# Output bias moved from VectorE into TensorE's accumulation, first and second FFN reordered at their seams, and TensorE fed with zeros in the opening

**Profile.** The page is one execution under the profiler, slowest core; times in us unless marked ns, Lnnn a source line. Parts: engine busy times, 40 slices in busy tenths (PEclk is TensorE's granted clock), DMA queues, the critical chain, the costliest instruction groups (busy, mean ns, idle before and its releaser), DMA issues.

```text
span 800.1 us, 17729 instructions; the slowest of 8 cores (793.7 to 800.1 us)
## 1 busy us (share of the span) xinstructions
PE 703.7 (88%) x5552; PEld 426.4 (53%) x5552; DVE 605.9 (76%) x1198; ACT 361.3 (45%) x667; POOL 306.1 (38%) x360
## 2 busy tenths in 40 slices
PE   1699999999999888979788989898868699999997
PEld 0484455556567555546364646464544355666553
DVE  3872988898865477979688987987698867778774
ACT  3444154323435565656466755565435332322331
POOL 3410132211220294959779695969340001110010
PEclk9899999999999989999899999999789899999999
DMA  9997389888893367869597887685769676334322
GB/s 179 204 165 124 93 249 191 180 171 159 149 179 109 54 119 159 173 126 199 112 177 142 183 161 153 139 182 129 184 122 199 145 165 188 100 110 132 108 61 95
DMA packets 207498, 119.36 MB, mean 149 GB/s; under 512 B 175152, under 2 KB 190000, under 8 KB 207408
## 3 DMA queue, kind: packets, MB, share of 16 engines
q1 hardware_dynamic: 191392, 103.30, 55.3%
q0 software_dynamic: 16016, 14.94, 14.5%
HBM read 57.40 MB, written 32.77 MB: 113 GB/s over the span
## 4 chain that ended last, share of the span: by engine, by line
PE 44%; DVE 20%; issue 12%; DMA 8%; POOL 7%; ACT 4%; SPq 3%; DVEq 1%; ACTq 0%; POOLq 0%
PE psum L1103 9%; PE psum L1115 8%; PE psum L1127 7%; PE psum L1149 6%; PE psum L1159 6%; DMA atfm<-attm 4%; PE psum L1141 4%; DVE psum L864 3%; DVE nmx L972 3%; POOL rt L333 2%; PE psum L1190 2%; ACT P L692 2%; DVE P L981 2%; SPq L486 2%; POOL qT L348 2%
## 5 line engine op out<-in xcount | busy, mean ns | idle before, releaser
L692 ACT ACTIVATE P<-psum,nmx 128x384 bf16<-128x384 f32 x272 | 135.9, 586 | 132.6 <-DVE nmx L972 132.6
L272 POOL TENSOR_SCALAR mv<-mv 128x1 f32<-128x1 f32 x53 | 13.9, 263 | 360.5 <-DVE mv L785 258.6
L972 DVE TENSOR_REDUCE nmx<-psum 128x2 f32<-128x768 f32 x136 | 123.3, 947 | 18.0 <-PE psum L1190 17.8
L330 POOL TENSOR_TENSOR rt<-raw,cosr 128x512 f16<-128x512 f16 x60 | 75.4, 1257 | 68.9 <-ACT raw L665 61.6
L981 DVE TENSOR_TENSOR P<-P,masks 128x1024 bf16<-128x1024 bf16 x68 | 67.8, 997 | 23.4 <-ACT P L692 23.1
L1159 PE MATMUL psum<-wo,atfm 128*128 128x512 f16 x272 | 70.6, 419 | 14.1 <-DMA atfm<-attm 14.1
L333 POOL TENSOR_TENSOR rt<-raw,sinr 128x512 f16<-128x512 f16 x60 | 79.6, 1327 | 0.0
L1141 PE MATMUL psum<-wqv,l2f 128*128 128x512 f16 x288 | 68.2, 391 | 11.6 <-ACT vaug L678 11.6
L665 ACT ACTIVATE raw<-psum,qkb_sb 128x256 f16<-128x256 f32 (+1 forms) x144 | 59.0, 484 | 24.7 <-PE psum L1149 17.8
L1127 PE MATMUL psum<-wv,kfa 128*128 128x512 f16 x288 | 65.0, 386 | 4.5 <-DVE kfa L857 4.5
L1103 PE MATMUL psum<-xka,wk 128*128 128x256 f16 x576 | 68.2, 282 | 0.3 <-issue 0.3
(11 more groups left out here) (91 smaller groups left out, 1036.9 us busy)
## 6 DMA issues: line engine op xcount, KB each, us to landing
xa<-x SPq DMA_DIRECT2D x18, 512.0 KB, 10.0
x<-xa SPq DMA_DIRECT2D x17, 512.0 KB, 6.4
xp<-x SPq DMA_DIRECT2D x17, 512.0 KB, 4.2
x<-xp SPq DMA_DIRECT2D x17, 512.0 KB, 3.6
xc<-x SPq DMA_DIRECT2D x16, 512.0 KB, 4.8
out<-xc SPq DMA_DIRECT2D x15, 512.0 KB, 2.6
ln<-l2t SPq DMA_DIRECT2D x18, 256.0 KB, 8.3
wk<-wk POOLq DMA_DIRECT2D x4, 512.0 KB, 21.2
```

The lines of the kernel that those rows point to most:

```text
L330: g.tensor_tensor(AP(rt[0], ofs, tok(1)), AP(src, ofs, tok(1)), AP(cosr, 256 * tab + ofs, [[512, 128], [0, 2], [1, 128 * n]]), ALU.mult)
L692: a.activation(P[n % 2][:, 384 * j:384 * (j + 1)], pb[j][:, 0:384], AF.Exp, bias=nmx[:, i:i + 1]).then_inc(S[f"ev{j}"], 1)
L972: v.tensor_reduce(nmx[:, 4 * (n % 2) + 2 * b:4 * (n % 2) + 2 * b + 2], AP(psum, 1024 * b, [[4096, 128], [512, 2], [1, 384]]), AX.X, ALU.ma ...
```

**Timings so far.**

| what | value |
|---|---|
| time, median of 2 runs | 805.0 us (802.39 to 807.62) |
| time of the profiled execution | 801.69 us |
| its span on the slowest core (core 2) | 800.1 us (cores: 793.7 to 800.1) |
| PE busy | 703.7 us, 88% |
| DVE busy | 605.9 us, 76% |
| ACT busy | 361.3 us, 45% |
| POOL busy | 306.1 us, 38% |
| PE busy in 0 to 40 us | 14.9 us |
| PE busy in 40 to 100 us | 60.0 us |
| PE / DVE / POOL busy in 400 to 500 us (attention) | 90.3 / 83.2 / 75.1 us |
| PE / DVE busy in 600 to 640 us (attention with second FFN) | 29.7 / 34.1 us |
| chain that ended last | PE 44%, DVE 20%, issue 12%, DMA 8%, POOL 7% |

**Reference program.**

```
x = x + 0.5 * ffn(layernorm(x), W_r, W_k, W_v, mu_r, mu_k)
x = x + attn(layernorm(x), Wqkv, Wqkv_bias, Wo, Wo_bias, rope)
x = x + 0.5 * ffn(layernorm(x), W_r, W_k, W_v, mu_r, mu_k)

def ffn(x, ...):                      # x: (4, 4096, 1024)
    x_prev = x shifted by one position (zeros in front)
    xr = mu_r * x + (1 - mu_r) * x_prev
    xk = mu_k * x + (1 - mu_k) * x_prev
    return sigmoid(xr @ W_r.T) * (square(relu(xk @ W_k.T)) @ W_v.T)

def attn(x, ...):                     # 16 heads of 64, window 128 to each side
    q, k, v = split(x @ Wqkv + Wqkv_bias); q, k = rope(q), rope(k)
    return softmax(q @ k.T / 8 + window_mask) @ v @ Wo + Wo_bias
```

**Modification.** It does six things. (1) `borep` is built in the attention stage instead of in the first FFN, split into two f16 parts that sit in rows 0 and 32 of `bo2`, and each output product starts with a ninth matmul of 64 rows (`ones` times `bo2`); VectorE's `add_bo`, 17 adds of 128x1024, is gone. (2) In the opening the first pair's mix and first two key units come ahead of the norms and transposes of blocks 2 and 3, and the third key units of pair 1 ahead of blocks 4 and 5; VectorE, ScalarE, TensorE and the bank order follow, the identity is loaded ahead of the small tensors, and blocks 4 and 5 are loaded after the second quarter of wk. (3) TensorE runs 18, 4 and 14 products of zeros, 512 columns each, ahead of the first transpose, the second, and the first key units. (4) The second FFN's mixes take other steps of the loop: the first pair's `mix_d` is at step 5 of p = 8 instead of step 3, and so on. (5) For p = 10 the units rotate over seven banks instead of three. (6) GpSimd's `rstd` and ScalarE's `apply3` of the second FFN's early norms move by a unit or a step.

```diff
...
 def b_units(p, s):
+    if (p, s) == (1, 5):
+        return [("bo", 0), ("bo", 1)]
     if p <= LAST:
...
     half = lambda keys, h: [key for key in keys if key[3] == h]
-    return (turned[0] + turned[1] + turned[2] + turned[3] + u[0][0][:2] + turned[4] + turned[5] + u[0][0][2:]
-            + u[1][0] + u[2][0] + half(u[0][1], 0) + half(u[1][1], 0) + half(u[2][1], 0) + turned[6] + turned[7]
+    return (turned[0] + turned[1] + u[0][0][:2] + turned[2] + turned[3] + u[0][0][2:] + u[1][0][:3] + turned[4]
+            + turned[5] + u[1][0][3:] + u[2][0] + half(u[0][1], 0) + half(u[1][1], 0) + half(u[2][1], 0) + turned[6] + turned[7]
             + half(u[0][1], 1) + half(u[1][1], 1) + half(u[2][1], 1)
...

-    every, three = list(range(8)), [5, 6, 7]
+    every, three, seven = list(range(8)), [5, 6, 7], [0, 1, 2, 3, 5, 6, 7]
     u = [ffn_units("a", p) for p in range(LAST + 1)]
...
                 rotate(key, every)
-        if p == 5:
-            for h in range(2):
-                rotate(("bo", h), every)
     for p in range(11):
...
             for key in b_units(p, s):
-                rotate(key, every if 8 * p + s < 12 else three)
+                rotate(key, every if 8 * p + s < 12 else (three if p < 10 else seven))
             if group(p, s):
...
     l2_tm = [at(f"l2t{i}", [128, DM], F16, U0 + 78336 + 2 * K * i) for i in range(2)]
-    borep = at("borep", [128, DM], F32, U0 + 83456)
+    bo2 = at("bo2", [64, DM], F16, U0 + 83456)
+    ones = at("ones", [64, 128], F16, U0 + 85504)
     l3_tm = at("l3t", [128, DM], F16, U0 + 81408)
...
     xp = [at(f"xp{i}", [128, DM], F32, U0 + 4 * K * i) for i in range(2)]
+    borep = at("borep", [128, DM], F32, U0 + 4 * K)
     kT = at("kT", [128, 8, 7 * 128], F16, U0 + 8 * K)
...
                     rope(key)
-                r = {0: 2 * p - 4, 2: 2 * p - 3}.get(s, 0)
-                if 1 <= r <= EARLY:
-                    rstd("c", r)
+                    r = {("K", 0): 2 * p - 4, ("K", 3): 2 * p - 3}.get((key[0], key[2]), 0)
+                    if 1 <= r <= EARLY:
+                        rstd("c", r)
         for r in range(EARLY + 1, 18):
...
         load_a(1)
+        y.dma_start(ident[:, :], ident_d).then_inc(S["ident"], 16)
         for t, src in ((mu, mu_d), (bsel, bsel_d), (qkb, qkb_d), (vb, vb_d)):
             y.dma_start(t[:, :], src).then_inc(S["small"], 16)
-        y.dma_start(ident[:, :], ident_d).then_inc(S["ident"], 16)
         for r in (2, 3):
             load_a(r)
-        y.wait_ge(S["appl_a"], 2)
+        y.wait_ge(S["gwk1"], 16)
         for r in (4, 5):
...
         y.dma_start(mask[:, :, :], mask_d.rearrange("p (k t) -> p k t", k=3)).then_inc(S["late"], 16)
-        y.dma_start(borep[:, :], AP(wob_d.tensor, 0, [[0, 128], [1, DM]])).then_inc(S["late"], 16)
         store_x1(1)
...
             store_l2(16 + t)
+        y.wait_ge(S["sx1"], 16 * stores_of_x(17))
+        y.dma_start(borep[:, :], AP(wob_d.tensor, 0, [[0, 128], [1, DM]])).then_inc(S["wob"], 16)

...
                 y.wait_ge(S["appl2"], 18)
+                if r == 2:
+                    y.wait_ge(S["bias"], 3)
             else:
...
         a.activation(rz[:, 0:1], half[:, :], AF.Identity).then_inc(S["warm"], 1)
-        for r in range(4):
+        for r in (0, 1):
             apply("a", r)
             turn(r)
+        for r in (2, 3):
+            apply("a", r)
         for u in range(2):
+            relu("a", 0, u)
+        for r in (2, 3):
+            turn(r)
+        for u in range(2, 4):
             relu("a", 0, u)
...
             apply("a", r)
+        for u in range(3):
+            relu("a", 1, u)
+        for r in (4, 5):
             turn(r)
-        for u in range(2, 4):
-            relu("a", 0, u)
-        for p in (1, 2):
-            for u in range(4):
-                relu("a", p, u)
+        relu("a", 1, 3)
+        for u in range(4):
+            relu("a", 2, u)
         for r in (6, 7):
...
                     exps(*group(p, s))
-                if s == 2 and 1 <= 2 * p - 4 <= EARLY:
+                if s == 3 and 1 <= 2 * p - 4 <= EARLY:
                     apply3(2 * p - 4)
...
         v.memset(half[:, :], -0.5).then_inc(S["const"], 1)
-        for r in range(4):
+        v.memset(bufs["a"]["kfm"][1][:, 0:2, :], 0.0).then_inc(S["zero"], 1)
+        for r in range(2):
             stats("a", r)
...
         def add_bias(h):
-            v.wait_ge(S["late"], 32)
+            v.wait_ge(S["wob"], 16)
             v.wait_ge(*full(("bo", h)))
...

+        def split_bias():
+            step(v.memset(ones[:, :], 0.0))
+            v.wait_ge(S["dve"], own[0])
+            step(v.memset(ones[0:1, :], 1.0))
+            step(v.memset(ones[32:33, :], 1.0))
+            for h in range(2):
+                v.wait_ge(*emptied(("bo", h)))
+            step(v.tensor_copy(bo2[:, :], borep[0:64, :]))
+            v.wait_ge(S["dve"], own[0])
+            v.tensor_tensor(bo2[32:64, :], borep[32:64, :], bo2[32:64, :], ALU.subtract).then_inc(S["bias"], 1)
+
         mix_d("a", 0)
         mix_k("a", 0)
-        for r in (4, 5):
+        for r in (2, 3, 4):
             stats("a", r)
...
         mix_k("a", 1)
+        stats("a", 5)
         mix_r("a", 0)
...
                 gates("a", p - 1, 1)
-            if p == 6:
-                add_bias(0)
-                add_bias(1)
             square("a", p, 0)
...

-        biased = {}
-
-        def add_bo(r):
-            x = xp[(r + 1) % 2]
-            v.wait_ge(S[f"xl{r % 2}"], 16 * ((r + 1) // 2))
-            step(v.tensor_tensor(x[:, :], x[:, :], borep[:, :], ALU.add))
-            biased[r] = own[0]
-
         def add_w(key):
...
             v.wait_ge(*full(key))
-            v.wait_ge(S["dve"], biased[r])
+            v.wait_ge(S[f"xl{r % 2}"], 16 * ((r + 1) // 2))
             v.tensor_tensor(x, bank(key)[:, :], x, ALU.add).then_inc(evac_sem(key), 1)
...
                     normalise(*before)
-                if s == 2 and 1 <= 2 * p - 3 <= 17:
-                    add_bo(2 * p - 3)
-                if s == 7 and 1 <= 2 * p - 2 <= 17:
-                    add_bo(2 * p - 2)
+                if (p, s) == (1, 4):
+                    v.wait_ge(S["late"], 16)
+                if (p, s) == (1, 5):
+                    for h in range(2):
+                        add_bias(h)
+                    split_bias()
                 if s == 1 and 1 <= 2 * p - 4 <= EARLY:
...
                     stats3(2 * p - 3)
-                if (p, s) == (8, 3):
+                if (p, s) == (8, 5):
                     mix_d("c", 1)
...
                     mix_k("c", 1)
-                if (p, s) == (9, 1):
+                if (p, s) == (9, 2):
                     mix_r("c", 1)
...
                     mix_d("c", 2)
-                if (p, s) == (9, 5):
+                if (p, s) == (9, 4):
                     mix_k("c", 2)
...
                     mix_k("c", 3)
-                if (p, s) == (10, 5):
+                if (p, s) == (10, 6):
                     mix_r("c", 3)
-                if (p, s) == (10, 6):
                     gates("c", 2, 0)
...
                 t.wait_ge(S[f"atf{r % 2}"], 16 * ((r + 1) // 2))
+            if (r, h) == (1, 0):
+                t.wait_ge(S["bias"], 3)
             ps = open_bank(key)
+            t.matmul(ps[:, :], ones[:, :], bo2[:, 512 * h:512 * (h + 1)], start=True, stop=False)
             for c in range(8):
                 last = t.matmul(ps[:, :], attn_fm[r % 2][:, c, :], wo[:, c, 512 * h:512 * (h + 1)],
-                                start=(c == 0), stop=(c == 7))
+                                start=False, stop=(c == 7))
             last.then_inc(S[f"full{FILL[key][0]}"], 1)
...

-        for r in range(4):
-            turn(r)
+        def idle_products(n):
+            z = bufs["a"]["kfm"][1]
+            for i in range(n):
+                t.matmul(pb[7], z[:, 0, 0:128], AP(z, 0, [[2048, 128], [1, 512]]), start=True, stop=True)
+
+        t.wait_ge(S["zero"], 1)
+        idle_products(18)
+        turn(0)
+        idle_products(4)
+        turn(1)
+        idle_products(14)
         for u in range(2):
             keys("a", 0, u)
+        turn(2)
+        turn(3)
+        for u in range(2, 4):
+            keys("a", 0, u)
+        for u in range(3):
+            keys("a", 1, u)
         turn(4)
         turn(5)
-        for u in range(2, 4):
-            keys("a", 0, u)
-        for p in (1, 2):
-            for u in range(4):
-                keys("a", p, u)
+        keys("a", 1, 3)
+        for u in range(4):
+            keys("a", 2, u)
         for h in range(2):
...
             ffn_pair("a", p)
-            if p == 5:
-                bias_product(0)
-                bias_product(1)

...
                         out_proj(key)
+                    elif key[0] == "bo":
+                        bias_product(key[1])
                     elif key[0] == "kc":
```

(2 more changed lines are left out.)

**After the run.** The kernel now needs 0.75% less time.

The kernel after takes 799.35 us (median of 24 runs), the kernel before 804.19 us (23 runs). The ratio is 0.9925, 95% interval 0.9903 to 0.9947: the change saves about 6.0 us (0.0075 of 804.19). That is clear of the noise, but under 1%, and a third of the 19 us that were forecast.

What follows compares the result with a forecast made beforehand. Nothing was taken as saturated: TensorE waits in the opening, and TensorE and VectorE hold each other up in attention. Opening 6, attention 6 and seam 7 make 19 us off 805, so 786 us, 771 to 800 eight times in ten.

Steps and rivals of the forecast that it cites:

- the opening: Kernel's start: keys some 5 us earlier by mixing pair 0 first; 6 us off in all, passed on by full TensorE.
- attention: Attention loop: 14 of VectorE's 33.5 us count, 8 us of added products against them; net 6 us off.
- the seam: Attention's end and second FFN's start: later mix and seven banks save about 7 of 14 us of TensorE waits.
- the zeros: Opening: products of zeros should raise TensorE's clock, which costs the first 32 key products about 2 us.
- the ninth products: Attention: 34 added TensorE products of 512 columns, about 0.24 us each, 8 us, nearly all on the path.
- The seven banks: Seam: with the later mix, save about 7 of 14 us; TensorE waits 7.8 us for banks VectorE empties.
- VectorE's adds: Attention: 17 adds of 1.97 us removed, 33.5 us of VectorE work, of which 14 us were counted as gain.

**Why the prediction was right in its direction and wrong in its size.**

The prediction was 786 us (771 to 800), 19 us off: 6 in the opening, 6 net in attention, 7 in the seam, the stretch in which attention ends and the second FFN begins. Measured were 799.35 us, just inside the upper end of the range, and a saving of 6.0 us (by the ratio 0.9925). The main cause: the new opening and one moved mix gave back about 11.5 us of what the rest gained. With the old opening and that one line put back, and all else of the change kept, the kernel took 0.9782 of the time before (17.5 us off) instead of 0.9925. That these 17.5 us are near the forecast 19 is luck: the parts that were kept save them in attention (19.4 us shorter), while the opening is as before and the seam still 4.8 us longer.

- **The opening was said to save 6 us, 2 by zeros that raise the clock and the rest by keys that start 5 us earlier.** This step failed, and its sign was wrong: with the opening of before, the kernel after took 0.9812 instead of 0.9925, so the new one costs 9 us. The keys did start 5 us earlier (19.8 instead of 24.9, median of the cores). What failed is that TensorE, taken to be full from 40 us on, would pass this on. I looked at the first wait that the change shortens and not at the last: the opening ends when the keys of the third pair of blocks are done, these need blocks 4 and 5, and the change has put those two blocks' loads, statistics and transposes later. TensorE waited 4.77 us for the mix of that pair. With blocks 4 and 5 alone back in their place, the receptance products started at 53.2 us instead of 58.3, and the kernel took 0.9872.
- **The zeros were said to bring the 2 us of the low clock back.** They did not. Without them the kernel took 0.9849, 6.1 us less than with them. The first 32 key products did run faster behind them (4.7 us against 5.8, average of the cores), but TensorE still waited for loads and mixes after that, and the groups behind those waits ran slower than without the zeros (9.2 against 8.1 us for 64 products), so that all key products of the opening took the same time, 26.9 and 26.8 us. The granted clock says the same: from 28 to 46 us it was 0.72 to 0.91 on the eight cores with the zeros and 0.91 to 1.00 without. The two levels of the clock show in the rows: on core 0 sixteen products of 256 columns take 3.57 us behind a wait of 3.73 us, near the lower level of 1.2 GHz (16 times 256 columns are 3.41 us there), at a granted clock of 0.50, and 1.91 us elsewhere. The Trainium skill, page "TensorE: Matmul & The Clock Gate", section "Loop structure matters more than you think", says that long waits between matmuls drop TensorE to its lower clock; that row agrees (3.57 against 1.91 us). Why the clock fell sooner with the zeros, and where most of the 6.1 us lies, stays open: the trace shows 1.4 us of it at the start of the receptance products.
- **The seam was said to save 7 of 14 us of waits.** This failed too. From the first product of the second FFN to the last W product the stage grew from 72.3 to 80.6 us. About 3 us of that are the ninth products of the four W units that lie in it, which the forecast had put down to attention: with the ninth products alone the stage took 75.4 us. `mix_r`, the second half of the first pair's mix, went one step later, to the step just ahead of the products that need it; TensorE's wait for it grew from 1.4 to 5.6 us, and the 16 products behind the wait took 5.1 us instead of 3.6. With that one line put back the kernel took 0.9844, 6.5 us less. The seven banks did shorten the waits for VectorE's evacuation from 7.8 to 3.0 us, but banks shared with the scores brought a new wait of 2.9 us. And the 6.4 us wait for the first mix stayed as it was: `mix_k`, which the first products need, kept its step beside GpSimd's rotary work, where its eight multiplications took 6.16 us before and 6.14 after (last section).
- **Attention was said to gain 6 us net, 14 from 17 adds gone and 8 lost to the products.** The gain was much larger, 16.8 us from the first K product to the first product of the second FFN. This term was mis-sized in both of its parts, and I left out a part of the change: the norm for the second FFN, for which GpSimd's and ScalarE's operations move by a unit or a step. I had the row (TensorE waited 11.6 us for V evacuations, three times) and didn't ask what ScalarE waited for: GpSimd's norm, 14.9 us in three waits. Alone this part saves 4.1 us (0.9949) and makes attention 4.9 us shorter; the ninth product alone saves 6.4 (0.992) and makes attention 8.6 us shorter. The remaining 3.3 of the 16.8 us are not shown by a run of their own: the later first half of the mix is a likely share, since VectorE stood 4.86 us for its load on core 0 before and not after. With the waits TensorE's low clock went too, which the forecast had at nothing here: the granted clock from 240 to 560 us rose from 0.951 to 0.985 (means of the cores), up to 11 us by estimate.
- **The ninth products were sized at 8 us.** They cost more. A W unit took 3.55 us from its first product to the next group before (591.95 to 595.50 us on core 0) and 4.29 us after (533.74 to 538.03 on core 3); 17 times the 0.74 us is 12.6 us. With the ninth products alone the kernel still gained 6.4 us, so by this estimate VectorE's adds were worth about 19 us (6.4 + 12.6), more than the 14 I counted, the clock included.

The forecast direction held because attention carried it; two terms of the sum, the opening and the seam, had the wrong sign, and attention was too small by 11 us.

**What to carry to other kernels.**

When a stage is reordered, follow the last thing that it needs, not the first: moving the first pair forward started the first keys 5 us earlier and ended the opening 2.9 us later, because blocks 4 and 5 paid for it. In a loop of in-order engines, look for the wait behind the wait: an 11.6 us wait of TensorE on ScalarE was a 14.9 us wait of ScalarE on GpSimd, and two moved operations removed both, though 4.1 us was all that came of it. Read the granted clock beside the waits: shorter waits in attention went with a clock of 0.985 instead of 0.951. And bundle such changes with care: here a saving of 17.5 us and a loss of 11.5 us were shipped as one gain of 6.

**What the hardware showed that was not expected.**

**A 64-row product costs more than a 128-row one in this place.** W units on core 0 of the kernel before, then on core 3 of the kernel after:

```profile
591.95 3.61 PE L1159 MATMUL psum<-wo,atfm 128*128 128x512 f16 x16 [0.41 <-DMA atfm<-attm]
595.50 0.50 PE L1190 MATMUL psum<-kT,qT 32*128 32x384 f16 x8
```

```profile
533.74 0.37 PE L1174 MATMUL psum<-bo,ones 64*128 64x512 f16 x1
534.04 1.90 PE L1176 MATMUL psum<-wo,atfm 128*128 128x512 f16 x8
535.88 0.39 PE L1174 MATMUL psum<-bo,ones 64*128 64x512 f16 x1
536.19 1.90 PE L1176 MATMUL psum<-wo,atfm 128*128 128x512 f16 x8
538.03 0.50 PE L1207 MATMUL psum<-kT,qT 32*128 32x384 f16 x8
```

Sixteen products of 128 rows take 3.55 us to the next group, 0.22 us each. Each added product of half the rows makes the unit 0.37 us longer (0.74 us for two: 4.29 us to the next group instead of 3.55). No run shows why.

**VectorE's multiplications take nearly four times as long beside GpSimd.** The same eight on core 0 of the kernel after, first while GpSimd works on the rotary embedding, then when GpSimd has no more work:

```profile
559.50 6.14 DVE L851 TENSOR_SCALAR xkc<-xrc,mu_sb 128x256 f16<-128x256 f16 x8
...
603.46 1.65 DVE L851 TENSOR_SCALAR xkc<-xrc,mu_sb 128x256 f16<-128x256 f16 x8
```

Beside the first row GpSimd runs one instruction of 1.15 us after another; from 600 to 650 us it is busy 0.00 us (the last of the five busy times):

```profile
559.00:567.00 8.00, 2.60 (x36) 1.81 (x33) 7.79 (x11) 2.49 (x6) 7.28 (x8) 0.91 0.58 164
600.00:650.00 50.00, 42.73 (x293) 21.63 (x290) 34.32 (x81) 15.39 (x29) 0.00 (x0) 0.93 0.52 135
```

The Trainium skill, page "SBUF — State Buffer", section "SBUF: two separate sides", says that GpSimd and VectorE, the latter with instructions of certain kinds, share a port pair which one of them holds for a whole instruction while the other stands; the rows agree (6.14 against 1.65 us). It is a likely reason why the 6.4 us wait for the second FFN's first mix outlived the change; no run moved these multiplications away from GpSimd's work.
